# Queries, keys and contexts of a two-layer attention kernel moved in transfers of 16 spaced rows, in three load groups

**Profiler page.** One profiled execution on the slowest core, in us unless ns is written; L12 is line 12 of the kernel. 1 busy time (PEld: TensorE's weight loads), 2 busy tenths in 40 slices (PEclk: granted clock), 3 DMA queues, 4 the chain that ended last, 5 costly groups with the idle time before them and its releaser, 6 DMA issues.

```text
span 801.6 us, 11887 instructions
## 1 busy us (share of the span) xinstructions
PE 647.1 (81%) x4341; PEld 278.0 (35%) x4356; DVE 393.2 (49%) x950; ACT 504.6 (63%) x615; POOL 244.5 (31%) x275
## 2 busy tenths in 40 slices
PE   3376988479996367898999749979996999879994
PEld 2022323123443111232221111311144768557772
DVE  3830420265574646245151063670027985978573
ACT  3265788358774167867979929889972454425542
POOL 5331443223122401022020100351032664446563
PEclk9687999599997668999999979999998999989997
DMA  4261012610001553000001455000020000000000
GB/s 142 57 91 40 1 25 40 116 37 2 1 2 18 74 73 49 1 1 1 1 1 36 60 117 179 1 1 1 1 33 20 1 1 1 0 1 26 2 14 13
DMA packets 18493, 25.68 MB, mean 32 GB/s; under 512 B 3136, under 2 KB 10176, under 8 KB 18432
## 3 DMA queue, kind: packets, MB, share of 16 engines
q1 hardware_dynamic: 15616, 20.41, 11.8%
q0 software_dynamic: 1280, 2.10, 2.5%
q10 hardware_dynamic: 1536, 2.38, 1.4%
HBM read 6.91 MB, written 1.05 MB: 10 GB/s over the span
## 4 chain that ended last, share of the span: by engine, by line
PE 47%; issue 13%; DVE 11%; ACT 11%; DMA 6%; SPq 5%; POOL 3%; ACTq 3%; DVEq 0%; POOLq 0%; another core or an unknown queue 0%
PE ps L1340 15%; ACT prob L611 11%; PE ps L1315 8%; PE ps L1373 4%; SPq L301 4%; PE ps L1375 4%; PE ps L1374 4%; DMA ctxT<-o_all 3%; ACTq L301 3%; PE ps L1411 2%; PE ps L1414 2%; DMA qaug<-shT 2%; PE ps L1412 2%; DVE h L930 1%; PE ps L1268 1%
## 5 line engine op out<-in xcount | busy, mean ns | idle before, releaser
L611 ACT ACTIVATE prob<-ps 128x1024 f32<-128x1024 f32 x400 | 384.5, 1026 | 127.7 <-PE ps L1315 113.7
L1340 PE MATMUL ps<-prob,v_cur 128*32 128x256 f32 (+2 forms) x2304 | 248.3, 499 | 31.5 <-issue 28.8
L1315 PE MATMUL ps<-qaug,kaug 64*128 64x512 bf16 (+3 forms) x896 | 160.6, 382 | 67.3 <-ACT prob L611 27.6
L434 POOL TENSOR_TENSOR h_lo<-h,h_hi 128x512 fp32r<-128x512 f32 x78 | 103.0, 1321 | 134.6 <-ACT h_hi L630 87.7
L1315 PEld LDWEIGHTS ps<-qaug,kaug 64*128 64x128 bf16 x896 | 38.4, 94 | 260.8 <-ACT prob L611 173.5
L454 POOL TENSOR_SCALAR_AFFINE_SELECT prob<-prob 128x256 f32<-128x256 f32 x128 | 54.7, 446 | 160.9 <-ACT prob L611 160.0
L855 DVE COPY o_all<-ps 128x512 f32<-128x512 f32 x32 | 22.1, 690 | 166.2 <-PE ps L1340 166.0
L1340 PEld LDWEIGHTS ps<-prob,v_cur 128*32 128x32 f32 x2304 | 52.9, 111 | 110.3 <-issue 91.9
L623 ACT ACTIVATE gate_act<-ps 128x512 f32<-128x512 f32 x72 | 43.1, 598 | 76.1 <-PE ps L1375 76.0
L1373 PE MATMUL ps<-xT_hi,moe_hi 128*128 128x512 f32 x144 | 69.5, 483 | 10.0 <-DVE h L897 9.2
L630 ACT ACTIVATE h_hi<-h 128x512 fp32r<-128x512 f32 x72 | 45.0, 626 | 28.5 <-DVE h L897 24.6
(11 more groups left out here) (169 smaller groups left out, 691.3 us busy)
## 6 DMA issues: line engine op xcount, KB each, us to landing
kaug<-kpart SPq DMA_DIRECT2D x48, 96.0 KB
qaug<-qpart SPq DMA_DIRECT2D x36, 96.0 KB
moe_raw<-in_moe SPq DMA_DIRECT2D x18, 192.0 KB, 3.6
ctxT<-o_all SPq DMA_DIRECT2D x16, 128.0 KB
denT<-o_all POOLq DMA_DIRECT2D x16, 128.0 KB, 7.4
kaug<-kpart SPq DMA_DIRECT2D x48, 32.0 KB
qaug<-qpart ACTq DMA_DIRECT2D x12, 96.0 KB
x<-in_x SPq DMA_DIRECT2D x2, 512.0 KB, 6.1
```

Of the source, the lines that this page charges most:

```text
L434: nc.gpsimd.tensor_tensor(h_lo[:, r, :], h_32[:, r, :], h_hi[:, r, :].bitcast(F32), ALU.subtract)\
L611: nc.scalar.activation(prob[:, g % RING, :, :], ps[:, 2 * (g % SB):2 * (g % SB) + 2, :], ACT.Exp, scale=SCALE[LAYER[i]]).then_inc(sem("exp ...
L1315: last = nc.tensor.matmul(ps[:, buf + a, col:col + count], kaug[half, p, kt * P:(kt + 1) * P], qaug[half, p, first:first + count], start=T ...
L1340: last = nc.tensor.matmul(ps[j:j + VW, O_BANK, col:col + count], v_cur[:, (PAIRS * i + p) % 3, kt, a, :], prob[:, (BASE[i] + p * n + chunk ...
```

**Starting point.**

| what | before |
|---|---|
| median of 3 runs | 813.7 us (803.58 to 815.92) |
| the profiled execution | 803.37 us, span 801.6 us |
| TensorE busy | 647.1 us (81%) |
| ScalarE busy | 504.6 us (63%) |
| VectorE busy | 393.2 us (49%) |
| GpSimd busy | 244.5 us (31%) |
| transfers on queue q1 | 15,616 packets, 20.41 MB |
| granted TensorE clock, mean | 0.913 |
| chain that ended last | TensorE 47%, issue 13%, VectorE 11%, ScalarE 11%, DMA 6%, SyncE's queue 5%, ScalarE's queue 3% |

**Computes.**

```python
x = x + _layernorm(_L0_attn_ref(_layernorm(x), Wq, Wk, Wv, Wo, bo))      # causal
x = x + _layernorm(_L0_ffn_ref(_layernorm(x), w_gate, w_up, w_down))     # silu(gate) * up, hidden 384
x = x + _layernorm(_L1_attn_ref(_layernorm(x), ...))                     # no mask
x = x + _layernorm(_L1_ffn_ref(_layernorm(x), ...))                      # 16 experts, 4 chosen, 2 shared
...
scores = jnp.einsum('bhqd,bhkd->bhqk', q, k)      # 16 heads of 8 features
attn = jax.nn.softmax(scores / jnp.sqrt(jnp.float32(hd)), axis=-1)
ctx = jnp.einsum('bhqk,bhkd->bhqd', attn, v)
ctx = ctx.transpose(0, 2, 1, 3).reshape(b, n, h * hd)
return ctx @ Wo + bo
```

**Patch.** The row of feature d of slot s in a half of `qaug` or `kaug` was 8 s + d and is now 8 d + s. The 16 rows of both heads are then eight apart through all 128 rows, and one transfer with a step of eight writes them; the shift rows are 6 and 70, and one transfer writes both. The values stand in every fourth column of `v_cur`, so the contexts of both heads of a tile are rows four apart of `o_all`, the denominators are read from the rows next to them, and one transfer stores both heads. A group takes 13 transfers in place of 26, a store 2 in place of 4, and each moves twice the rows. The bytes are the same. There are three groups of 2, 3 and 3 pairs in place of two of 2 and 6. In instance 1 the later queries are issued by SyncE and no longer by ScalarE between its exponentials.

```diff
--- before.py
+++ after.py
@@ -28,7 +28,7 @@
 PARTS = 3
 
 SLOTS = [(i, j) for i in range(PARTS) for j in range(PARTS) if i + j < PARTS]
-SHIFT_ROW = HD * len(SLOTS)
+SHIFT_ROW = len(SLOTS)
 AUG_ROWS = 64
 NBUF = 3
 VW = 32
@@ -117,7 +117,9 @@
 FFN_ITEMS = NH2 * FH
 MOE_FIRST = B * FFN_ITEMS
 NB = 3
-GROUPS = ((0, 2), (2, 8))
+GROUPS = ((0, 2), (2, 5), (5, 8))
+AUG_STEP = 8
+V_STEP = 4
 
 PROJECT = {1: (14, 18), 2: (6, 10), 3: (13, 17)}
 TURN = {1: (38, 40), 2: (32, 34), 3: (38, 40)}
@@ -280,8 +282,8 @@
 
         x_v = x_in.rearrange("b (t p) d -> p (b t) d", p=P)
         out_v = out.rearrange("b (t p) d -> p (b t) d", p=P)
-        AUG_DMAS = 2 * (2 * len(SLOTS) + 1)
-        STORES = 2 * NH2
+        AUG_DMAS = 2 * len(SLOTS) + 1
+        STORES = NH2
         PIECE = 3
 
         def item_of(q):
@@ -292,24 +294,20 @@
             c, n = item_of(q)
             return c * E + max(0, n - ES)
 
-        def load_rows(eng, tile, part, g, at_row):
+        def load_rows(eng, tile, part, g, slot):
 
             first, last = GROUPS[g]
-            for a in range(2):
-                row = a * AUG_ROWS + at_row
-                source = HD * (2 * first + a * (last - first))
-                eng.dma_start(tile[row:row + HD, first:last, :], part[source:source + HD * (last - first), :])\
-                    .then_inc(sem("aug_dma", g), 16)
+            eng.dma_start(tile[slot:P:AUG_STEP, first:last, :], part[2 * HD * first:2 * HD * last, :]).then_inc(sem("aug_dma", g), 16)
 
         def load_k(eng, g, part=None):
             for s, (i, j) in enumerate(SLOTS):
                 if part in (None, j):
-                    load_rows(eng, kaug, kpart[:, j, :], g, s * HD)
+                    load_rows(eng, kaug, kpart[:, j, :], g, s)
 
         def load_q(eng, g, part=None):
             for s, (i, j) in enumerate(SLOTS):
                 if part in (None, i):
-                    load_rows(eng, qaug, qpart[:, i, :], g, s * HD)
+                    load_rows(eng, qaug, qpart[:, i, :], g, s)
 
 
         def store_heads(eng, i, first, target, stored):
@@ -320,11 +318,8 @@
             quarters = QUARTERS[CAUSAL[LAYER[i]]]
             for tile in range(NH2):
                 one, two = (quarters.index((tile, block)) for block in range(2))
-                for a in range(2):
-                    j = 32 * (2 * tile + a) + first
-                    eng.dma_start(target[a * HD * PAIRS:(a + 1) * HD * PAIRS, :]
-                                  .rearrange("p (f q) -> p f q", q=QUARTER)[:, one:two + 1:two - one, :],
-                                  o_all[j:j + HD, :, :]).then_inc(stored, 16)
+                eng.dma_start(target[:, :].rearrange("p (f q) -> p f q", q=QUARTER)[:, one:two + 1:two - one, :],
+                              o_all[2 * VW * tile + first:2 * VW * (tile + 1):V_STEP, :, :]).then_inc(stored, 16)
 
         @block.sync
         def _(sp):
@@ -339,18 +334,13 @@
 
             def load_shift(g):
                 first, last = GROUPS[g]
-                for a in range(2):
-                    row = a * AUG_ROWS + SHIFT_ROW
-                    source = 2 * first + a * (last - first)
-                    sp.dma_start(qaug[row:row + 1, first:last, :], shT[source:source + last - first, :])\
-                        .then_inc(sem("aug_dma", g), 16)
-
-            def load_group(i, g, keys_only=False):
+                sp.dma_start(qaug[SHIFT_ROW:P:AUG_ROWS, first:last, :], shT[2 * first:2 * last, :]).then_inc(sem("aug_dma", g), 16)
+
+            def load_group(i, g):
                 if i:
                     sp.wait_ge(sem("scores_ready"), BASE[i - 1] + GROUPS[g][1] * CHUNKS_OF[i - 1] // PAIRS)
                 load_k(sp, g)
-                if not keys_only:
-                    load_q(sp, g)
+                load_q(sp, g)
                 load_shift(g)
 
             def by_parts(i):
@@ -360,7 +350,8 @@
                     load_k(sp, 0, part)
                 sp.wait_ge(sem("shift_ready"), i + 1)
                 load_shift(0)
-                load_group(i, 1)
+                for g in range(1, len(GROUPS)):
+                    load_group(i, g)
 
             def by_groups(i):
 
@@ -369,7 +360,8 @@
                 sp.wait_ge(sem("shift_ready"), i + 1)
                 load_group(i, 0)
                 store_heads(sp, i - 1, 0, ctxT, sem("ctx_stored"))
-                load_group(i, 1, keys_only=i == 1)
+                for g in range(1, len(GROUPS)):
+                    load_group(i, g)
 
 
             def load_experts(first, last):
@@ -465,7 +457,7 @@
 
             def beside_second():
                 yield LAG + 1
-                store_heads(pool, 0, HD, denT, sem("den_stored"))
+                store_heads(pool, 0, 1, denT, sem("den_stored"))
                 yield PREP[2]
                 inverse_deviation()
                 split_k(2)
...
@@ -574,11 +566,6 @@
             def feed_forward(i, k):
 
                 b = BATCH[i - 1]
-                if i == 1:
-                    act.wait_ge(sem("q_step", 1), 4)
-                    for s, (part, _) in enumerate(SLOTS):
-                        yield 0
-                        load_rows(act, qaug, qpart[:, part, :], 1, s * HD)
                 yield TURN[i][0] + 2
                 high_input("ffn", b, 0, 7)
                 yield TURN[i][1] + 2
@@ -842,7 +829,7 @@
                 i, p = divmod(pair, PAIRS)
                 if p == 0:
                     dve.wait_ge(sem("v_taken", i), NH2)
-                nc.vector.tensor_copy(v_cur[:, pair % 3, :, :, 0:HD],
+                nc.vector.tensor_copy(v_cur[:, pair % 3, :, :, 0:V_STEP * HD:V_STEP],
                                       v_all[:, i % 2, p, :, :].rearrange("p t (a d) -> p t a d", a=2))\
                     .then_inc(sem("v_loaded"), 1)
 
```

More of the change, by code:

```diff
@@ L484, in _ @@
             masks(1, beside_second())
-            store_heads(pool, 1, HD, denT, sem("den_stored"))
+            store_heads(pool, 1, 1, denT, sem("den_stored"))
             for _ in range(2):
@@ L492, in _ @@
             split_k(3)
-            store_heads(pool, 2, HD, denT, sem("den_stored"))
+            store_heads(pool, 2, 1, denT, sem("den_stored"))
             for _ in range(2):
@@ L497, in _ @@
             pool.wait_ge(sem("comb_ps"), NH2)
-            store_heads(pool, 3, HD, denT, sem("den_stored"))
+            store_heads(pool, 3, 1, denT, sem("den_stored"))
             for q in range(CHUNKS * EA):
```

**After the run.** Run time went down by 6.6%.

The changed kernel takes 754.64 us, median of 4 runs (752.99 to 757.43), against 810.7 us (803.58 to 815.92) for the kernel before. The ratio is 0.9339, with a 95% interval of 0.9258 to 0.942. The ratio is of fast runs alone: the run of 815.92 us, over 1.5% above the quickest of its kernel, is left out, so the ratio is not the quotient of the two medians. The profiled executions have spans of 751.2 and 801.6 us.

What follows compares the result with a forecast made beforehand. The prediction took issuing and landing transfers at the seams between attention instances as the bound, TensorE and ScalarE elsewhere. Its terms, 10.8 + 3 + 11 + 2 + 6 + 4 + 2 = 38.8 us, took 813.7 to about 775, range 757 to 796.

Steps and rivals of the forecast that it cites:

- The strongest rival: At every seam, spaced rows move more slowly, doubled transfers take over twice as long, about 820 us; no separate chance given.
- Halved issues: At the seams, 13 loads a group instead of 26 and fewer store issues shorten the waits; no single size given.
- Instance 0, minus 13.8: Second load group lands before TensorE needs it, minus 10.8 us; slow matmuls after the stall go, perhaps 3 more.
- Instance 1, minus 13: SyncE takes ScalarE's loads in a third group: minus 11 us, and 2 for matmuls slowed by stalls.
- Instance 2, minus 6: At its start TensorE waits 14.3 us for queries; half of ScalarE's issues go, arithmetic stays: minus 6 us.
- Instance 3 and the experts, minus 4 and minus 2: Projection's 7.4 us wait shrinks with fewer store issues, minus 4; halved last-store issue shortens the last router's chain, minus 2.

**Why the prediction was right in the whole and wrong in its main step.**

The stretch of an instance, below, runs from one first issue of the store of contexts to the next, in one profiled execution of each kernel; instance 0's starts with the kernel.

**Direction and size.** The forecast was 775 us, 38.8 less than before, with a chance of 0.91 for over 2% faster. The kernel takes 754.64 us, 56 less than the 810.7 that the kernel before took in all its runs. The median lies 2.4 us below the lower end of the stated range, 757 us. (The forecast started from 813.7 us; the measured ratio of 0.9339 makes 759.9 of that, inside the range.) The place of the gain was right: it lies at the seams between the attention instances. The size was too small, because one effect was missing and had even been named with the opposite sign. That the sum came as near as it did is in part luck: the stalls that it counted were there and went away, but after instance 0 they went chiefly because the stores moved faster, which it had not foreseen.

**The main cause.** Of the 56 us, about half comes from where the stored rows lie: adjacent before, four apart now. With three groups, narrow transfers of 8 rows, and all loads issued by SyncE, the kernel took 787.51 us with adjacent rows and 762.27 with the same transfers on spaced rows. With only the stores put back to adjacent rows it took 788.47 us. So with these groups the spacing of the stores is worth about 25 us, and that of the loads nothing that can be measured. The mean rate in the first 6 us of the last store rose with the reach of its rows: 58 GB/s for adjacent rows, 101 for two apart, 142 for four apart, at the same number and size of packets.

**A rule that fits the order.** The Trainium skill, page "SBUF — State Buffer", section "Door 1: The DMA port swizzle", says that DMA bandwidth depends on how many of 16 ports the partitions of a transfer reach, that four neighbouring partitions share a port, and that partitions 32 apart share one too. By that rule eight adjacent rows reach two ports, rows two apart four, and rows four apart eight; the order of the measured rates, 58, 101 and 142 GB/s, agrees. The page's figure of about 27 GB/s a port would give an estimate of some 109 GB/s for the four ports that the contexts and denominators of one tile, on adjacent rows, reach together. The 58 GB/s are a mean that holds the start of the store, and slices of 2 us moved up to 136 while a second tile was on its way too, so these runs neither bear that figure out nor refute it. By the same rule, loads eight apart reach four ports in place of two, and yet no gain was seen from it (787.51 and 788.47 us). There the DMA engines were busy for a quarter of the time only, and SyncE issued one load of 48 KB every 0.6 to 0.7 us. That the ports are the cause is the page's account; the runs show the effect of the rows and not the ports.

**The strongest rival was turned round.** The prediction held that spaced rows might move more slowly and lead to 820 us. They move faster: 142 GB/s against 58 in the first 6 us of the last store, which took 8.4 us in all in place of 13.8.

**Halved issues.** The prediction put the gain in the number of issues. That step failed. With three groups and every issue back, but rows spaced, the kernel took 762.27 us, so twice the width is worth only about 8 us there. What it is worth with two groups was not tried. What looked like the price of an issue, 8.32 us for the last four stores, was mostly the sequencer held back by slow transfers: four stores on spaced rows, of the same size, issue in 3.21 us.

**Instance 0, minus 13.8.** The forecast took 10.8 us for TensorE's wait on the second group of loads, and 3 for matmuls slowed by it. The stretch lost 13.7 us: the stall of 10.76 us is gone, and TensorE's busy time fell by 2.5 us as its mean granted clock rose from 0.89 to 0.93. What had made the stall was the landing more than the issuing: SyncE had issued the whole group by 54.22 us, while TensorE still had work until 55.02, but its last transfer landed 12.20 us after its issue, behind loads on adjacent rows that had moved at 77 GB/s. The reason given, a smaller second group, was sufficient alone: adjacent rows and narrow transfers in three groups took 124.7 us for this stretch in place of 136.8. It was not needed: with one large second group of wide transfers on spaced rows, which moved at 216 GB/s, TensorE did not stall either.

**Instance 1, minus 13.** The stretch lost 13.0 us (8.9 of waits, and 4.1 of TensorE's busy time at a mean granted clock of 0.95 in place of 0.87), but the step behind it failed. Taking the loads from ScalarE to a third group on SyncE, and nothing else, left it at 117.8 us against 116.3: the loads waited behind slow stores in SyncE's queue, which held twelve loads for 13.59 us. With spaced and wide transfers and ScalarE still issuing, it took 106.9 us. In the kernel before, two issues on ScalarE took 1.39 us until the store of the contexts began, and up to 5.76 us behind it. The fast stores had to come first.

**Instance 2, minus 6.** The stretch lost 8.2 us. The wait for the first loads fell from 14.3 to 7.5 us, about as forecast, but halved issues are not the main reason: with narrow transfers on spaced rows, every issue kept, it was 8.2 us already, and 11.9 with only the stores' rows adjacent again. ScalarE's twelve loads at this place took 14.52 us to issue before and 9.53 with the same transfers on spaced rows. The rest of the wait is mostly arithmetic that was not touched.

**Instance 3 and the experts, minus 4 and minus 2.** These terms were mis-sized: 9.6 and 5.9 us. Both follow a store. The expert stretch takes 208.9 us with adjacent stores, 203.4 with spaced narrow ones and 202.9 with the changed kernel, so nearly all its gain is that of the spacing, and the forecast of 2 us counted only saved issues. In instance 3 the projection's wait of 7.4 us is gone; with adjacent stores and everything else of the narrow kernel on spaced rows, 6.8 us of it stood. Spaced, wide transfers in the old grouping give 6.2 us (145.2 to 139.0), and three groups most of the rest (139.2 with two groups, 135.6 with three).

**How the parts add up.** In the old layout, three groups and the move from ScalarE bring about 20 us (807.61 to 787.51); the spacing then brings 25.2 more (to 762.27), and the width about 8. In the other order, spaced and wide transfers bring 46 us (807.61 to 761.23), and three groups and the move from ScalarE another 6.6 (to 754.64). Both parts remove the same stalls, so their gains cannot be summed.

**What to carry to other kernels.**

Before merging small transfers, look at which rows each of them reads and writes: stores of eight adjacent rows moved at 58 GB/s in their first 6 us and stores of eight rows four apart at 142, at the same issue count, and in this kernel the layout of a matmul's output columns decided that for free. When a sequencer takes more than its usual time for an issue (here 0.66 us), price the transfers that are still under way and not the number of issues. And before moving loads to a quieter queue, see what is ahead of them there; twelve loads behind a slow store took 13.59 us to issue, and 8.45 behind a fast one.

**What the runs showed of the hardware that was not expected.**

- A slow transfer costs busy time on the DMA engines, not just waiting. The stores of denominators took 2.7% of the engines' time with adjacent rows, 1.8% with rows two apart, 1.6% with the same and denominators elsewhere, and 1.1% with rows four apart, always with 1,280 packets and 2.10 MB.
- Two queues that store from the same four-row blocks slow each other: with rows two apart, moving the denominators to other blocks raised the mean rate of the last store's first 6 us from 101 to 122 GB/s and took 4.9 us off the kernel.
- Spreading the destination rows of the loads from adjacent to eight apart changed nothing that could be measured in the kernel's time with three groups (787.51 and 788.47 us), though twelve of them took 7.43 us to issue in place of 8.37. Those loads came one every 0.6 to 0.7 us and kept the DMA engines busy for a quarter of the time. Whether spacing speeds larger loads was not tried by itself; 77 GB/s on adjacent rows against 216 with spaced rows and twice the width holds both changes.
- In the kernel before, the shift rows of the second group, 24 KB in all and issued last, landed 12.20 us after their issue, behind the group's loads on adjacent rows.
